# The wait for the last added rows moved from GpSimd to SyncE in a graph and mixture-of-experts kernel

### Which function is being tuned?

```python
edge_index = jnp.stack([src, dst])
x = x + _L0_gnn_ref(_layernorm(x), edge_weight, bias, edge_index)   # x @ W.T + bias, W built from 21250 edges
x = x + _L0_ffn_ref(_layernorm(x)[None], router_w, w1, b1, w2, b2)[0]
# _L0_ffn_ref: top 2 of 8 experts, softmax of their logits,
#   sum over both of weight * (gelu(x @ w1[e].T + b1[e]) @ w2[e].T + b2[e])
```

### What does the change do?

The three waits for `y_added` leave the end of GpSimd's stream and stand at the end of SyncE's, with the semaphore increment behind each. SyncE loads the number of the last chunk into a register of its own for it. Nothing else is different.

```diff
@@ block.sync, behind the loop over the experts
+            last = sp.value_load(last_two[0:1, 1:2], min_val=E - 1, max_val=CHUNKS_MAX - 1)
+            for p in range(SP):
+                sp.wait_ge(y_added[p], 16 * last + 16)
+                sp.sem_inc(S["sp_passed"], 1)
@@ block.gpsimd, at its end
             add_chunk(second_last, False)
             add_chunk(last, False)
-            for p in range(SP):
-                pool.wait_ge(y_added[p], 16 * last + 16)
-                pool.sem_inc(S["pool_passed"], 1)
```

### What did one profiled run look like?

How to read it: one execution, slowest core, us unless ns; L and a number is a source line. 1 busy time by engine, 2 the same in 40 slices (tenths; PEclk the granted TensorE clock), 3 DMA queues, 4 the chain that set the end, 5 groups by cost and what they waited for, 6 DMA issues and landing times.

```text
span 517.8 us, 9804 instructions
## 1 busy us (share of the span) xinstructions
PE 430.0 (83%) x2624; PEld 255.3 (49%) x2625; DVE 317.3 (61%) x650; ACT 266.1 (51%) x419; POOL 168.4 (33%) x363
## 2 busy tenths in 40 slices
PE   1066778699999999621899999999999999999980
PEld 0044445255455555311665656656566565656630
DVE  3969997567888877753555473755736466464120
ACT  1558998244344443220654855659566494663220
POOL 5568000234746655533202314032140411403021
PEclk9998999899999999855699999999999999999995
DMA  5012532479898998414856949869596795905142
GB/s 180 13 28 69 142 77 68 143 236 308 276 290 228 266 268 223 145 43 109 288 184 169 314 141 291 266 188 287 139 311 245 199 302 133 278 0 84 24 58 48
DMA packets 38817, 91.48 MB, mean 177 GB/s; under 512 B 8796, under 2 KB 17774, under 8 KB 38766
## 3 DMA queue, kind: packets, MB, share of 16 engines
q1 hardware_dynamic: 25982, 62.51, 35.8%
q0 software_dynamic: 8224, 27.31, 25.2%
q10 hardware_dynamic: 4576, 1.24, 1.0%
HBM read 65.31 MB, written 21.73 MB: 168 GB/s over the span
## 4 chain that ended last, share of the span: by engine, by line
PE 49%; DMA 1%; ACT 0%; POOL 0%; DVE 0%; issue 0%; POOLq 0%; ACTq 0%
PE psW L1433 21%; PE psA L1452 16%; PE psW L1452 8%; PE psT L1418 3%; DMA arena<-rows,gidx 1%; PE psA L1418 0%; POOL out L521 0%; DVE xln L1176 0%; ACT xln L707 0%; PE psW L1418 0%; ACT xTs L700 0%; ACTq L707 0%; POOLq L540 0%; POOLq L541 0%; POOLq L520 0%
## 5 line engine op out<-in xcount | busy, mean ns | idle before, releaser
L1433 PE MATMUL psW<-xTs,arena 128*128 128x336 f16 x768 | 112.5, 309 | 1.0 <-ACT xTs L700 1.0
L1433 PEld LDWEIGHTS psW<-xTs,arena 128*128 (+1 forms) x768 | 75.8, 99 | 37.3 <-issue 1.2
L1202 DVE SCALAR_TENSOR_TENSOR arena<-staging,arena 128x1024 f32 x56 | 66.1, 1221 | 44.3 <-ACT arena L719 44.0
L1452 PE MATMUL psA<-arena,xin 128*128 (+3 forms) x384 | 85.5, 379 | 0.0
L521 POOL DMA_INDIRECT out<-xb,dest_i x16 | 25.1, 1572 | 179.6 <-ACT xb L707 179.6
L1452 PEld LDWEIGHTS psA<-arena,xin 128*128 128x128 f16 (+1 forms) x384 | 40.9, 107 | 38.6
L1294 PE MATMUL psW<-arena,xTs 128*128 128x512 f16 x240 | 56.1, 387 | 2.7 <-issue 2.7
L1294 PE MATMUL psA<-arena,xTs 128*128 128x512 f16 x240 | 55.2, 379 | 1.4 <-DMA arena<-staging 1.4
L719 ACT ACTIVATE arena<-staging 128x1024 f32 x56 | 56.0, 1046 | 0.1
L1270 PE MATMUL psW<-arena,xTs 128*128 x256 | 38.6, 299 | 16.3 <-issue 13.9
L572 ACT ACTIVATE arena<-arena,whi 128x128 f16<-128x128 f16 x144 | 43.8, 392 | 16.1 <-DVE arena L850 16.1
(11 more groups left out here) (181 smaller groups left out, 596.1 us busy)
## 6 DMA issues: line engine op xcount, KB each, us to landing
staging<-w1u SPq DMA_DIRECT2D x32, 512.0 KB, 5.3
staging<-w2u SPq DMA_DIRECT2D x32, 512.0 KB, 5.9
xb<-bias SPq DMA_DIRECT2D x10, 512.0 KB, 8.5
xb<-x POOLq DMA_DIRECT2D x10, 512.0 KB, 8.2
out<-arena SPq DMA_DIRECT2D x10, 512.0 KB, 7.6
rows<-staging SPq DMA_DIRECT2D x10, 512.0 KB, 4.5
xin<-x SPq DMA_DIRECT2D x8, 512.0 KB, 5.7
arena<-b SPq DMA_DIRECT2D x8, 512.0 KB
```

The costliest lines, as they stand in the source:

```text
L1202: dve.scalar_tensor_tensor(base[:, 1, :], staging[:, u, :], SCALE, base[:, 0, :], ALU.mult, ALU.subtract).then_inc(S["lo_done"], 1)
L1433: ins = pe.matmul(psH[:, f], slot[:, wpart, k // 2, cols], xsT[:, part, k, :], start=(k == 0 and part == 0 and wpart == 0), stop=(k == KB ...
L1452: ins = pe.matmul(psY[p][0:n, b, :], hT[:, part, f, first:first + n], slot[:, wpart, RING + f, b * HALF:(b + 1) * HALF], start=(f == 0 and ...
```

### What were the times without the change?

| | |
|---|---|
| time, median of 3 runs | 517.76 us (517.72 to 518.13) |
| the profiled execution's own time | 519.64 us |
| its span | 517.8 us |
| busy in the span: PE / DVE / ACT / POOL | 83% / 61% / 51% / 33% |
| busy between 507.6 and 517.8 us: PE, DVE, ACT, POOL | 0.00 us each |

### Faster or slower?

Faster: a run takes 0.77% less time than it did.

| | before | after |
|---|---|---|
| median time | 517.94 us (517.72 to 519.09, 4 runs) | 514.60 us (513.56 to 514.87, 4 runs) |
| ratio to before | | 0.9923, 95% interval 0.9905 to 0.9942 |
| span of the profiled execution | 517.8 us | 512.9 us |
| start of the last add's instruction | 506.15 us | 504.26 us |
| from there to the end of the span (the tail) | 11.65 us | 8.64 us |

The change made the kernel faster by 3.3 us by the medians, 3.0 to 4.9 by the interval of the ratio. The tail is 3.0 us shorter. The remaining 1.9 us between the two spans lie ahead of the last add, and what made them was not tried. The profiled execution of before took 519.64 us, 1.88 above the 517.76 us that its kernel was first timed at, and that of after 514.71, close to its median; so the spans alone would put the gain too high, and the tail is the better measure.

What follows compares the result with a forecast made beforehand. The end was taken as bound by the last add's landing, then GpSimd's DRAIN; without its waits, 507.56 + 6.45 + 0.15 = 514.15, 3.6 us off the time, giving 514.1 us, range 512.4 to 517.8.

Steps and rivals of the forecast that it cites:

- the sum: At the block's end: 507.56 us + DRAIN 6.45 = 514.0, plus 0.15 of closing = 514.15; 3.6 us off, time 514.1.
- the end is landing, then DRAIN: At the block's end before the change: add lands about 511.05 us, then GpSimd's 6.447 us DRAIN runs to 517.65.
- SyncE's part is free: On SyncE, waiting at the end for 79.4 us: its register load and waits up to 511.1 us cost nothing.
- the DRAIN needs its own 6.45 us behind the end of the descriptors, and nothing else: GpSimd's closing DRAIN: own work, beginning at 507.56 us while the data travel, taking the same 6.447 us.
- The other case: GpSimd's closing DRAIN counts from its issue near 506.1 us: as much as 5.1 us goes, 512.6 us.
- The rival: GpSimd's DRAIN needs its 6.4 us behind the landing at 511.05; end stays about 517.6; chance within 0.2%: 0.27.

### Why was the prediction right, with one term of the sum too small?

**The main cause.** GpSimd's closing DRAIN (the instruction that each engine runs at the end of the block) took 6.447 us, and before the change it could only begin when the last indirect add had landed, at 511.1 us of a span of 517.8. Without the wait on GpSimd it began at 504.0 and ended 3.2 us behind the landing, so a part of its work was done while the add travelled. From the start of the last add to the end of the program (the tail) 11.65 us became 8.64, and the time fell from 517.94 to 514.60 us (ratio 0.9923, interval 0.9905 to 0.9942). With the waits put back on GpSimd, and those of SyncE kept, the kernel took what it took before (ratio 1.000, interval 0.9986 to 1.0013), with the same DRAIN of 6.447 us.

**That the end is landing, then DRAIN: right.** In the last 6.6 us before the change only this DRAIN ran; every other engine's was over by 505.4 us.

**That SyncE's part is free: right.** Its register load took 0.493 us at 436.4, some 73 us before its last wait was over, and it then waited another 3.3 us for the other engines, of which GpSimd's DRAIN ended last.

**That the DRAIN needs its own 6.45 us behind the end of the descriptors, and nothing else: the step that missed.** The prediction let the DRAIN end 6.45 us behind the last add's descriptors (in the trace the end of its instruction), for a gain of 3.6 us and a time of 514.1. In the tail the gain was 3.0 us, since the DRAIN ended 7.0 us behind that end. It is bound to two things. With a 3.07 us iota (another GpSimd instruction) behind the last add and the landing unchanged, it ended 6.5 us behind the iota. With the landing pushed from 5.2 to 8.3 us behind the add's start by four loads, and GpSimd's instruction unchanged at 1.41 us, it ended 3.2 us behind the landing, though that was 10.1 us behind the end of the instruction. In the changed kernel the second bound is the later one: landing at 509.46, end at 512.68. So the term that was mis-sized is the DRAIN's part behind the end of the add's instruction: 7.0 us and not 6.45. That the forecast came so close is in part luck, as the two bounds lie only half a microsecond apart here (512.12 and 512.66); with the later landing of the run with the loads, the same sum would have missed by 10.1 - 6.45 = 3.7 us. The other case, 512.6 us if the DRAIN counts from its issue, did not come either: the run with the iota shows it counting from the end of GpSimd's last work.

**The rival, no change because the DRAIN looks after outstanding DMAs: half right.** It does follow the landing, but by 3.2 us and not by its whole 6.4; the other half was done before it.

**What the 6.45 us are.** They go with the DMAs that GpSimd issued since its last DRAIN. In the kernel before there were 78 and the DRAIN took 6.447 us with all landed, 0.0827 us for each. A DRAIN added ahead of the last chunk's three adds had 75 before it, all landed, and took 6.202 us, also 0.0827 for each. The part behind the last landing was 3.2 us with 78 DMAs, 1.6 at a DRAIN added after 36 of them, 1.8 at the closing DRAIN of that run, after the other 42, some 0.04 for each, and 0.2 with 3. It goes with neither packets nor bytes: the three adds are 384 of the 8224 packets of this queue, 4.7%, and 3 of 78 DMAs, 3.8%, and the DRAIN without them was 3.8% shorter; the 36 DMAs were 35% of the packets and 29% of the bytes, but half of the 3.2 us stood behind their landing. A count of the rows moved, 80 to 128 for each DMA, is not told apart from a count of DMAs. The runs with a DRAIN added were timed once each. What the DRAIN does for each DMA, and why half of it stood behind the landing, was not shown.

### What carries over to other kernels?

Look at the closing DRAIN of each engine at the end of the block: where one is long and begins behind a wait, as GpSimd's 6.447 us here, try the wait on an engine whose DRAIN is short, as SyncE's 7 ns, so that the two overlap. Then ask what the long DRAIN is still bound to; here its remainder stood behind the last landing, and the gain was 3.0 us of the 3.6 that its length promised. A DRAIN that goes with earlier DMAs can also be paid in idle time: with one of 6.202 us added ahead of the last chunk's adds, where GpSimd was idle for 17.60 us, the tail was 5.52 us instead of 8.64, in one execution.

### What did the runs show of the hardware?

A closing DRAIN's length differed by engine and by history. SyncE's took 7 ns in every run. Those of TensorE, VectorE and ScalarE (4.075, 1.259 and 0.996 us in the kernel before) ended with their engines' last work: at 502.9, 504.1 and 505.4 us, with the last instructions of the three over at 502.8, 504.05 and 505.33. GpSimd's took 6447 ns with nothing in flight (no DMA packet moved from 511.2 us on), after 78 DMAs, and 5.565 us, ending 0.2 us behind the landing, with only 3 DMAs since a DRAIN added before them. The length has to be read in each trace.

Four loads of 512 KB, issued from 505.02 us on, just ahead of the last add at 505.74, delayed its landing from 5.2 to 8.3 us behind its start, while GpSimd's instruction for it kept its 1.41 us.
